# Layer norm of four tiles one by one, with the first query projections in pieces, in a fused attention and octonion feed-forward kernel

### What is the reference?

```python
xn = (x - mean) / sqrt(var + 1e-5)
q = xn @ wq.T + bq                 # 512 features: 32 heads of 16
k, v = xn @ wk.T + bk, xn @ wv.T + bv   # one head of 16
attn = softmax(causal(q k^T / 4)) v
# feed-forward: three ternary weights W -> mean|W| * clip(round(W / mean|W|), -1, 1),
# each expanded with octonion signs to a 512 x 1360 (or 1360 x 512) matrix
h = silu(xn @ Mgate) * (xn @ Mup)
out = x + attn @ wo.T + bo + h @ Mdown
```

### Which lines change?

Statistics, the reciprocal root and the normalisation go tile by tile for tiles 0 to 3, with the statistics of the next tile ahead of the normalisation of the last. The first four query projections are cut into pieces of 128 (tile 0), 128 (tile 1) and 256 tokens (tiles 2 and 3), set between the transposes; four warming products are left of ten. The query weights come in four transfers, one for each chunk of output features, with a semaphore each. The sum for the thresholds stands behind the last piece of the first projection; tiles 4 and 5 are transposed ahead of the last piece of the third, tiles 6 and 7 behind it. ScalarE squares the query weights between tiles 1 and 2, loads the sigmoid table right behind the key and value eviction, and expands chunks 2 and 3 of the down weights within the hidden stage (n = 1 to 4); VectorE expands chunks 0 and 1 ahead of it.

```diff
@@ -64,8 +64,9 @@
 BY_ACT = ((3,), (2, 3), (2, 3))
 BUILT = [sum(DC - len(by) for by in BY_ACT[:w]) for w in range(4)]
 BUILT_ACT = [sum(len(by) for by in BY_ACT[:w]) for w in range(4)]
-DOWN_FIRST = (0, 2)
-EXPANDED_AT = {2: (1, 3, 0), 3: (1, 3, 1)}
+FILLS = 9
+DOWN_FIRST = (0, 1)
+EXPANDED_AT = {1: (2, 0), 2: (2, 1), 3: (3, 0), 4: (3, 1)}
 EVEN_AT = [(0, 4), (0, 5), (0, 7), (0, 8), (0, 9), (1, 0), (1, 1), (1, 2), (1, 4), (1, 5), (1, 5)]
 ODD_AT = [(1, 7), (1, 8), (1, 9), (2, 1), (2, 2), (2, 4), (2, 5), (2, 7), (2, 8), (2, 9), (3, 1)]
 DOWN_AT = {}
@@ -87,9 +88,10 @@
 
 
 
-TILE_SETS = (slice(0, 2), slice(2, TT), slice(TT, NT))
+TILE_SETS = (slice(0, 1), slice(1, 2), slice(2, 3), slice(3, 4), slice(TT, NT))
+Q_PIECES = (slice(0, 1), slice(1, 2), slice(2, TT))
 LOADED = [0, 1, 2, 3, 4, 4, 5, 5]
-KEEP_WARM = 5
+KEEP_WARM = 4
 EPS = 1e-5
 WARM_UPS = 19
 XS = 1024.0
@@ -195,7 +197,8 @@
 
 
         x_ld = [sem(f"x_ld{i}") for i in range(max(LOADED) + 1)]
-        wq_ld, wkv_ld, wo_ld, small_ld = sem("wq_ld"), sem("wkv_ld"), sem("wo_ld"), sem("small_ld")
+        wq_ld = [sem(f"wq_ld{m}") for m in range(DC)]
+        wkv_ld, wo_ld, small_ld = sem("wkv_ld"), sem("wo_ld"), sem("small_ld")
         raw_ld = [sem(f"raw_ld{i}") for i in range(3)]
         filled, consts, zeros_ready = sem("filled"), sem("consts"), sem("zeros_ready")
         stats_done, mv_done, vare_ready, rstd_ready = sem("stats_done"), sem("mv_done"), sem("vare_ready"), sem("rstd_ready")
@@ -249,7 +252,9 @@
 
             load_x(0)
             load_x(1)
-            sp.dma_start(wq_sb[:], wqT.rearrange("(c p) n -> p c n", p=P)).then_inc(wq_ld, 16)
+            for m in range(DC):
+                sp.dma_start(wq_sb[:, :, m * P:(m + 1) * P],
+                             wqT.rearrange("(c p) n -> p c n", p=P)[:, :, m * P:(m + 1) * P]).then_inc(wq_ld[m], 16)
             load_raw(0, wg)
             load_raw(1, wu)
             load_x(4)
@@ -356,12 +361,12 @@
                 nc.gpsimd.tensor_tensor(qkscale[:, w:w + 1], norms[:, w:w + 1], half[:, 0:1], ALU.pow).then_inc(qkscale_ready, 1)
 
             pool.wait_ge(consts, 6)
-            rsqrt(TILE_SETS[0])
-            rsqrt(TILE_SETS[1])
+            for t in TILE_SETS[:TT]:
+                rsqrt(t)
             part_scale(0)
             pool.wait_ge(qkscale_ready, 1)
             nc.gpsimd.tensor_tensor(bq_scaled[:], bq_sb[:], qkscale[:, 0:1].to_broadcast([P, DC]), ALU.mult).then_inc(qkscale_ready, 1)
-            rsqrt(TILE_SETS[2])
+            rsqrt(TILE_SETS[TT])
             part_scale(1)
             pool.wait_ge(bo_ld, 16)
 
@@ -477,15 +482,18 @@
 
             def expand_down(n):
                 if n in EXPANDED_AT:
-                    _, c, part = EXPANDED_AT[n]
+                    c, part = EXPANDED_AT[n]
                     expand(c, 1, md, range(part * J // 2, (part + 1) * J // 2))
 
-            for n in range(TT):
-                turned_x(n)
+            turned_x(0)
+            turned_x(1)
             act.wait_ge(small_ld, 16 * 4)
-            act.wait_ge(wq_ld, 16)
+            for m in range(DC):
+                act.wait_ge(wq_ld[m], 16)
             squares_of(0, wq_sb[:].rearrange("p c n -> p (c n)"), hbuf[:, 0, 1:3, :].rearrange("p m t -> p (m t)"), (2.0 * D) ** 0.5 / TOP)
             squares_of(1, bq_sb[:], hbuf[:, 0, 3, 0:DC], 2.0 ** 0.5 / TOP)
+            turned_x(2)
+            turned_x(3)
             x_high(0)
             norm(0)
             act.wait_ge(qkscale_ready, 2)
@@ -511,8 +519,8 @@
             norm(1)
             q_full(7)
             kv_full()
-            act.wait_ge(tern_done, 3)
-            expand(DOWN_FIRST[1], 1, md, range(J))
+            act.wait_ge(filled, FILLS)
+            nc.scalar.activation(spare[:], ones[:, 0:1], ACT.Sigmoid)
 
             def sigmoid(m, b, rows):
                 n = 2 * m + b
@@ -533,6 +541,8 @@
             hidden_high(0, 0, P)
             sigmoid(0, 1, P)
             q_high(1)
+            act.wait_ge(tern_done, 3)
+            expand_down(1)
             hidden_high(0, 1, P)
             k_high()
 
@@ -549,7 +559,7 @@
                     rows = P if m < MF - 1 else FL
                     sigmoid(m, b, rows)
                     if m == MF - 1 and b == B - 1:
-                        act.wait_ge(filled, 9)
+                        act.wait_ge(filled, FILLS)
                         nc.scalar.activation(spare[:], ones[:, 0:1], ACT.Exp)
                     if B * m + b < B * DC:
                         q_high(B * m + b)
@@ -663,7 +673,11 @@
             statistics(TILE_SETS[0])
             statistics(TILE_SETS[1])
             normalise(TILE_SETS[0])
+            statistics(TILE_SETS[2])
             normalise(TILE_SETS[1])
+            statistics(TILE_SETS[3])
+            normalise(TILE_SETS[2])
+            normalise(TILE_SETS[3])
 
             def raw_sum(w):
                 dve.wait_ge(raw_ld[w], 16)
@@ -682,12 +696,12 @@
 
             raw_sum(0)
             raw_sum(1)
-            statistics(TILE_SETS[2])
+            statistics(TILE_SETS[TT])
             dve.wait_ge(total_ready, 1)
             thresholds(slice(0, 2), 7, slice(0, 2))
             dve.wait_ge(thr_ready, 2)
             negatives(0)
-            normalise(TILE_SETS[2])
+            normalise(TILE_SETS[TT])
             ternary(0)
             dve.wait_ge(small_ld, 16 * 4)
             expand(0, 0, mg)
@@ -706,7 +720,8 @@
             negatives(2)
             ternary(2)
             kv_scale()
-            expand(DOWN_FIRST[0], 1, md)
+            for c in DOWN_FIRST:
+                expand(c, 1, md)
 
             def hidden(m, b, rows, first=False):
                 n = 2 * m + b
@@ -785,9 +800,6 @@
                         k_pairs()
                     if B * m + b == 5:
                         k_stack()
-                    if B * m + b in EXPANDED_AT:
-                        c, _, part = EXPANDED_AT[B * m + b]
-                        expand(c, 1, md, range(part * J // 2, (part + 1) * J // 2))
                     for a in range(*MDT_AT.get(B * m + b, (0, 0))):
                         if a % 2:
                             copy_down(a)
@@ -848,6 +860,16 @@
                     last = nc.tensor.transpose(ps[:, n % 2, c * P:(c + 1) * P], xn[:, n % TT, c * P:(c + 1) * P], identf[:])
                 last.then_inc(xt_ready, 1)
 
+            def project_piece(m, tiles):
+                pe.wait_ge(xnT_ready, tiles.stop)
+                pe.wait_ge(wq_ld[m], 16)
+                t = slice(tiles.start * P, tiles.stop * P)
+                for c in range(DC):
+                    last = nc.tensor.matmul(ps[:, Q_BANK + m, t], wq_sb[:, c, m * P:(m + 1) * P], xnT[:, c, t],
+                                            start=c == 0, stop=c == DC - 1)
+                if tiles.stop == TT:
+                    last.then_inc(q_ready, 1)
+
             def project_q(u):
                 b, m = u // DC, u % DC
                 if b:
@@ -879,21 +901,30 @@
                 for _ in range(KEEP_WARM):
                     nc.tensor.matmul(ps[:, 7, :], zeros[:, 0:P], zeros, start=True, stop=True)
 
-            for n in range(TT):
-                transposes(n)
-                if n % 2:
-                    keep_warm()
-            pe.wait_ge(xnT_ready, TT)
-            pe.wait_ge(wq_ld, 16)
-            project_q(0)
+            transposes(0)
+            keep_warm()
+            project_piece(0, Q_PIECES[0])
+            project_piece(1, Q_PIECES[0])
+            transposes(1)
+            project_piece(2, Q_PIECES[0])
+            project_piece(3, Q_PIECES[0])
+            project_piece(0, Q_PIECES[1])
+            transposes(2)
+            project_piece(1, Q_PIECES[1])
+            transposes(3)
+            project_piece(2, Q_PIECES[1])
+            project_piece(3, Q_PIECES[1])
             norm(0)
+            project_piece(0, Q_PIECES[2])
             pe.wait_ge(wsum_ready, 2)
             nc.tensor.matmul(ps[:, 7, 0:2], ones[:], wsum[:, 0:2], start=True, stop=True).then_inc(total_ready, 1)
-            project_q(1)
-            project_q(2)
-            for n in range(TT, NT):
-                transposes(n)
-            project_q(3)
+            project_piece(1, Q_PIECES[2])
+            transposes(4)
+            transposes(5)
+            project_piece(2, Q_PIECES[2])
+            transposes(6)
+            transposes(7)
+            project_piece(3, Q_PIECES[2])
             pe.wait_ge(xnT_ready, NT)
             project_q(4)
             pe.wait_ge(wsum_act, 1)
```

### What did one profiled run look like?

The page is one execution under the profiler, slowest core; times in us unless marked ns, Lnnn a source line. Parts: engine busy times, 40 slices in busy tenths (PEclk is TensorE's granted clock), DMA queues, the critical chain, the costliest instruction groups (busy, mean ns, idle before and its releaser), DMA issues.

```text
span 307.6 us, 8451 instructions
## 1 busy us (share of the span) xinstructions
PE 296.9 (97%) x3547; PEld 134.6 (44%) x3547; DVE 199.1 (65%) x395; ACT 177.4 (58%) x300; POOL 102.6 (33%) x143
## 2 busy tenths in 40 slices
PE   7899999989999999979999999999999999999994
PEld 2555444435544444524444444444444444444431
DVE  4894992676456656655878787876876878731124
ACT  1638958865543333456666686657765686556410
POOL 5120011769444444432323243224422243223120
PEclk9999999999999999978999999999999999999999
DMA  7960003457100000001122211222112220100003
GB/s 253 380 231 3 1 0 85 135 163 216 36 0 2 2 1 4 0 5 43 48 57 75 72 29 55 65 75 68 39 41 72 71 60 18 39 5 36 36 34 136
DMA packets 20711, 20.71 MB, mean 67 GB/s; under 512 B 6080, under 2 KB 17088, under 8 KB 20672
## 3 DMA queue, kind: packets, MB, share of 16 engines
q1 hardware_dynamic: 19808, 19.60, 20.6%
q10 hardware_dynamic: 864, 0.56, 0.6%
HBM read 15.69 MB, written 4.46 MB: 65 GB/s over the span
## 4 chain that ended last, share of the span: by engine, by line
PE 83%; ACT 6%; DVE 5%; issue 3%; DMA 1%; POOL 0%; POOLq 0%; SPq 0%; DVEq 0%
PE ps L929 19%; PE ps L958 12%; PE ps L1019 12%; PE ps L1030 11%; PE ps L856 9%; PE ps L1046 7%; PE ps L991 6%; PE ps L983 3%; ACT mgu L570 1%; DMA x_sb<-x 1%; ACT early L570 1%; PE ps L848 1%; DVE hid L720 1%; DVE gated L714 1%; PE ps L944 1%
## 5 line engine op out<-in xcount | busy, mean ns | idle before, releaser
L747 DVE TENSOR_REDUCE negm<-ps 128x2 f32<-128x512 f32 (+7 forms) x128 | 88.9, 743 | 14.6 <-PE ps L991 14.6
L929 PE MATMUL ps<-xhl,mgu 128*128 128x512 f16 (+1 forms) x352 | 78.4, 379 | 0.8 <-DVE hid L720 0.8
L570 ACT ACTIVATE early<-ps,escale 128x512 f32<-128x512 f32 x80 | 52.9, 686 | 28.8 <-PE ps L1019 28.7
L570 ACT ACTIVATE mgu<-ps,escale 128x512 f32<-128x512 f32 x80 | 53.2, 687 | 28.1 <-PE ps L1019 28.0
L1019 PE MATMUL ps<-raw,kstack 66*128 66x512 f16 x160 | 61.0, 389 | 1.7 <-ACT early L570 0.7
L958 PE MATMUL ps<-mdT,hbuf 128*128 128x512 f16 (+1 forms) x176 | 53.2, 387 | 0.0
L929 PEld LDWEIGHTS ps<-xhl,mgu 128*128 128x128 f16 (+1 forms) x352 | 34.1, 100 | 40.5 <-issue 1.5
L393 POOL TENSOR_SCALAR_AFFINE_SELECT mgu<-mgu 128x512 f32<-128x512 f32 x32 | 20.3, 634 | 56.1 <-ACT mgu L570 55.9
L393 POOL TENSOR_SCALAR_AFFINE_SELECT early<-early 128x512 f32<-128x512 f32 x32 | 20.3, 634 | 55.2 <-ACT early L570 55.0
L373 POOL TENSOR_TENSOR hbuf<-hid,hbuf 128x512 f16<-128x512 f32 (+1 forms) x22 | 25.7, 1168 | 36.0 <-ACT hbuf L527 36.0
L714 DVE SCALAR_TENSOR_TENSOR gated<-ps,sig 128x512 f32<-128x512 f32 (+1 forms) x22 | 15.2, 690 | 29.7 <-ACT sig L520 29.7
(11 more groups left out here) (110 smaller groups left out, 274.4 us busy)
## 6 DMA issues: line engine op xcount, KB each, us to landing
raw<-q_parts SPq DMA_DIRECT2D x128, 64.0 KB, 2.3
q_parts<-hbuf SPq DMA_DIRECT2D x8, 256.0 KB, 2.5
out<-x_sb SPq DMA_DIRECT2D x8, 256.0 KB, 2.0
early<-wqT SPq DMA_DIRECT2D x1, 1024.0 KB, 7.7
x_sb<-x SPq DMA_DIRECT2D x2, 512.0 KB, 11.9
wo_sb<-woT SPq DMA_DIRECT2D x1, 1024.0 KB, 15.5
raw<-wg SPq DMA_DIRECT2D x1, 680.0 KB, 9.1
raw<-wu SPq DMA_DIRECT2D x1, 680.0 KB, 10.4
```

The source lines that it names most:

```text
L570: nc.scalar.activation(dst, ps[:, 4 + s % 2, :].rearrange("p (h q) -> p h q", h=GH), ACT.Exp, scale=escale[:, 0:1]).then_inc(exp_ready, 1)
L747: last = nc.vector.tensor_reduce(negm[:, g % 2, 2 * a:2 * a + 2], ps[:, bank:bank + 2, col:col + keys], axis=AX.X, op=ALU.max, negate=True)
L929: last = nc.tensor.matmul(ps[0:rows, bank, :], w[:, c, m * P:m * P + rows], xh[:, c, t], start=c == 0 and h == 0, stop=c == DC - 1 and h == 1)
```

### What were the times without the change?

| | before |
|---|---|
| median of 3 runs | 308.46 us (308.07 to 309.65) |
| profiled execution, its own time | 309.35 us |
| its span | 307.6 us |
| TensorE busy | 296.9 us (97%) |
| VectorE busy | 199.1 us (65%) |
| ScalarE busy | 177.4 us (58%) |
| share of TensorE in the chain that ended last | 83% |

### What did the forecast say?

TensorE was taken to bound the kernel; the fifth projection would start between 0.7 us sooner and as much later, and the hidden stage's 0.79 us stall would go. Sum: 0.8 us off, 307.7 us, range 306.1 to 309.2.

### What happened to the run time?

Run time went down by 0.62%.

The new kernel took 306.37 us in the median of ten runs (304.35 to 307.25) against 308.2 us before (306.9 to 309.65): a ratio of 0.9938, 95% interval 0.9914 to 0.9961; the medians lie 1.8 us apart. The profiled execution took 305.75 us, its span is 304.0 us.

A forecast was written before the change was run, and what follows sets the result against it.

The forecast's parts named there:

- The likeliest case: Whole kernel: time within half a per cent of before, chance 0.62; faster had 0.28, slower 0.10.
- What bounds the kernel: From 12.77 us to the hidden stage, TensorE runs the projections almost without a gap and bounds the kernel there.
- The price of the pieces: First query projections: eight 128-token pieces cost up to 1.3 us more, from 0.13 us per 128x128 float32 transpose pass.
- First transposes: Kernel start: with normalisation tile by tile, the first transposes can come near 7.1 us instead of 8.83 us.
- Six fewer warming products: TensorE's start, before 12.77 us: six of ten warming products go, some 1.3 us gained.
- The wait ahead of tile 6: Behind the third projection: ScalarE evicts it before turning tile 4; some 1.4 us of idle TensorE instead of 0.57 us.
- The wait of tile 4 behind the threshold sum: Start: the threshold sum moves behind a 256-token piece, so tiles 4 and 5 may wait 0.2 us.
- the start of the fifth projection: TensorE's mark, near 30.0 us before: net, it starts between 0.7 us sooner and as much later.
- Late weights, the way to slower: First pieces: four weight transfers in 512-byte rows land late, TensorE waits 2 us more, pieces dearer: 310.2 us; slower, chance 0.10.
- The wait in the hidden stage: Hidden stage: VectorE's expansions between its products (2.62 us for four) go to ScalarE, and TensorE's 0.79 us stall goes.
- the earlier sigmoid table: Hidden stage: loading the table earlier shortens a chain that TensorE hid, so no more gain.
- The forecast's own reason: Hidden stage: moving VectorE's expansions between its products (2.62 us for four) to ScalarE removes TensorE's 0.79 us stall.

The follow-up runs named there:

- the start alone: The new kernel with the hidden stage's share of the change undone (expansions and sigmoid table as before): 307.31 us, ratio 0.9982 (0.9954 to 1.001).
- the hidden stage alone: The kernel before with only the hidden stage's share of the change (expansions and sigmoid table moved): 306.66 us, ratio 0.9972 (0.9946 to 0.9997).

### Why was the prediction right, and where its sum was not?

The forecast was 307.7 us, 0.8 us below before and likeliest within half a per cent of it. The time fell to 306.37 us, by 0.62% (0.39 to 0.86%): the right way and inside the range of 306.1 to 309.2 us, but at its lower edge. The likeliest case didn't come, and the gain was more than twice the forecast one (1.8 us in the medians, 2.3 us in the traces, against 0.8 us); that the time still lies inside the range is owed to the range's width.

The main cause of the gain is TensorE's start: with pieces of 128 tokens between the transposes it has work from 7.37 us on and begins the first hidden product 1.36 us sooner. The second is the hidden stage, where a wait of TensorE for hidden values (0.79 us) is gone and 0.96 us is won. At equal mean granted TensorE clock the start alone brought 0.5 to 1.0 us, the hidden stage alone 0.7 to 1.1 us, both 2.0 to 2.7 us (2.7 us at full clock, from one run of the new kernel).

- **What bounds the kernel: right.** The forecast said that TensorE's time at the start goes through to the end. When ScalarE turned two tiles sooner, so that a wait of 1.45 us fell away, the first hidden product came 1.69 us sooner (counted from the first transposes) and the span at full clock fell from 302.6 to 301.25 us. It goes through in full only with the hidden stage's share of the change: with the old hidden stage and the new start, a first hidden product that came 1.27 us sooner left 0.81 us behind the stage, since the wait there grew to 1.10 us.
- **The price of the pieces: the term that was mis-sized.** The forecast put up to 1.3 us on eight pieces of 128 tokens, from the 0.13 us between the passes of the transposes. Their starts in the new trace say otherwise: 1.88, 2.68, 0.90 and 1.79 us for two, three, one and two pieces, 7.25 us in all, 0.906 us each, where 128 tokens of a whole projection cost 0.869 us (two whole projections in a row take 6.95 us, eight times as many tokens). That is 0.3 us for all eight. The pieces of 256 tokens, 1.81, 1.88 and 1.73 us where the trace shows a start behind them, against half a whole projection's 1.74 us, add some 0.2 us. The weight loads stand in the trace with 0.19 us each and yet a pass of 128 columns comes every 0.113 us: they overlap. The Trainium skill, page "TensorE: Matmul & The Clock Gate", section "What happens when you issue a matmul", says so: the next tile's weights load while the running tile's product goes on.
- **The start's other terms.** First transposes: 7.1 us was forecast, 7.37 us came, since the warming products end only at 7.5 us. Six fewer warming products: 1.3 us, as forecast (0.216 us each). The wait ahead of tile 6: 1.4 us forecast, 1.45 us measured, 0.88 us more than before. The wait of tile 4 behind the threshold sum: 0.2 us forecast, none came. So 1.46 us of earlier start and 1.29 us of warming products, less 0.88 us of longer wait and less 0.5 us of dearer pieces, make 1.4 us, and 1.36 us is what the traces show. The forecast had put it at nought, give or take 0.7 us. The mark that it went by, the start of the fifth projection, moved from near 30.0 us to 28.60 us.
- **Late weights, the way to slower: it didn't happen.** The first piece began at 8.66 us, right behind the copy of its tile. Whether one transfer would have done as well is open: with it the time was 0.25 to 0.95 us higher at equal clock, but in its trace the weights and the first tile's copy both came at 9.2 us.
- **Why the early tile counts: by the pieces.** With the tile-by-tile layer norm but whole projections behind all four transposes, the first projection began at 12.47 us (12.77 us before), and only 0.2 to 0.35 us was left beyond the hidden stage's gain.
- **The wait in the hidden stage: size right, the reason only part of it.** 0.79 us was forecast, 0.96 us came. The forecast named the expansions that VectorE made between its products, and held the earlier sigmoid table for no gain, a chain that TensorE hid. That was the step that failed: with those expansions put back on VectorE, and ScalarE's new order (table first, the moved chunk within the stage) kept, they took 2.63 us for four and no wait came back. With all of the old order, but the new start, the wait grew to 1.10 us. What the new order does: ScalarE makes its first sigmoid at 47.75 us, some 0.8 us behind the products that it waits for (a quarter of 7.08 us from 45.19 us on), where it was 51.17 us before, behind a whole chunk of expansions (2.71 us) and the table (1.28 us). The chain sigmoid, gated product, hidden values then begins 3.4 us sooner, while TensorE is only 1.36 us sooner. At the place of the wait some 1.5 us of that is left, which takes in the held expansions: with them on VectorE the gated product behind them came at 60.57 us, where it was 63.54 us before (3.0 us sooner, TensorE 1.4 us). The forecast's own reason is not refuted by this. In the trace of before, the sigmoid of the product that TensorE waited for was done at 61.09 us, and VectorE took up its gated product only at 63.54 us, behind its expansions: 2.4 us late, three times the wait. So VectorE freed might have been enough as well; that is read from rows and not shown, since the late first sigmoid with VectorE free was not tried. The table and the moved chunk were not tried apart either. For the table's size the Trainium skill, page "ScalarE: Activation LUTs", section "What ACT_TABLE_LOAD costs", gives 1283 ns; the trace has 1.28 us. The drain of some 1380 ns that the section adds to each switch doesn't stand in these rows: the load begins 0.01 us behind ScalarE's last instruction, and the next one begins 0.02 us behind the load.
- **Why the medians moved by 1.8 us and not by 2.3 us.** The clock doesn't explain it. Each step of a run's mean granted clock costs about 1.2 us (before: 305.3 us at 1.000, 306.5 us at 0.993 to 0.994, 307.7 us at 0.988 to 0.989), but the ten runs of before, placed by their times, fall two, five and three on these levels, and the new kernel's ten one, seven and two, so that both medians lie on the middle one. There the runs of before span 306.2 to 306.7 us and those of the new kernel 304.0 to 305.4 us, with a median of 304.5 us; the profiled run, from which the 2.3 us are read, is one of the two fastest of the seven. The likeliest reason for the wider spread is the warming products: in the profiled runs they ended between 6.9 and 8.5 us, which before was hidden behind the layer norm and now sets the first transposes. With two tiles turned sooner, the run whose warming products ended near 8.5 us was 0.8 to 0.9 us longer than the three others at full clock. No trace of a slower run of the new kernel itself shows it. Over all runs 19 of 47 of before but one of ten of the new kernel went through without the fall to 1.2 GHz behind 131 us; whether the change itself makes that fall more frequent is not settled by ten runs.

### What carries over to other kernels?

When an engine that bounds the kernel waits at the start for the last of several tiles, cutting its first work into pieces by tile gains what the tile-by-tile producer alone does not; price a piece by the distance of starts of a stream of such passes, not by a single pass in a mixed one. A wait that vanishes behind a change of several parts can hang on any of them: put back one at a time before naming one. And list each run's granted clock beside its time: here it moved the time by 1.2 to 2.4 us, as much as the change.

### What did the runs show of the hardware?

- An fp16 expansion on VectorE (128x170, median 0.26 us) took up to 1.195 us while GpSimd ran a subtraction beside it; with four of them put back on VectorE in the hidden stage, they took 2.63 us against 0.78 us for the next four, when GpSimd's had ended. The first two of the four took 1.16 and 1.20 us and ended at 59.18 and 60.30 us, each within 0.1 us behind the end of a GpSimd subtraction (59.12 and 60.24 us); the other two took 0.26 us each. The Trainium skill, page "GPSIMD Engine Reference", section "Specifications", lists GpSimd's SBUF interfaces as shared with VectorE, with contention for VectorE's instructions in a 2-port mode or with two SBUF inputs; the rows fit a shared interface, and no row shows in which mode the expansions ran.
- Three waits of 0.4 to 0.7 us near 131 us were followed in some executions by a stretch at 1.2 GHz and in others, with the same waits, by none (the profiled runs with the start alone and with two tiles turned sooner). The price was 1.2 us or 2.4 us of 305 us.
- The 19 warming products took 5.69, 6.24, 6.24, 6.29, 6.88, 6.93, 7.22 and 7.24 us in eight profiled runs with nothing changed in them: a fixed number of such products is no fixed time. Their weight loads start every 0.43 us at first and every 0.22 us later, and what differs is how many go at the slow pace: 7 in the kernel before, 10 in the new one, 14 where two tiles were turned sooner. The granted clock that the profile lists for these stretches is 1.00 throughout, so it doesn't tell the two paces apart.
